# An attention layer's edge features are split into bf16 parts ahead of the layer, and VectorE's bookkeeping is spread over GpSimd, ScalarE and TensorE

**Profile.** How to read it: one execution, slowest core, us unless ns; L and a number is a source line. 1 busy time by engine, 2 the same in 40 slices (tenths; PEclk the granted TensorE clock), 3 DMA queues, 4 the chain that set the end, 5 groups by cost and what they waited for, 6 DMA issues and landing times.

```text
span 6342.7 us, 56660 instructions
## 1 busy us (share of the span) xinstructions
PE 2721.5 (43%) x13477; PEld 1920.8 (30%) x13478; DVE 3695.1 (58%) x4665; ACT 1289.9 (20%) x1247; POOL 4439.1 (70%) x3863
## 2 busy tenths in 40 slices
PE   3530000000000000002677777777777777777776
PEld 1110000000000000001455555555555555555555
DVE  8321111121122122233799998999899899888887
ACT  3540000000000000001222222222222222222322
POOL 0325777777777777756777777777777777777774
PEclk9999999999999999997888888988888888888888
DMA  5891000000000000000000000000000000000000
GB/s 156 276 295 12 7 7 7 7 7 7 7 7 7 7 7 7 7 8 10 10 10 10 10 10 10 12 10 10 10 12 10 12 10 9 12 12 10 12 12 5
DMA packets 143381, 168.16 MB, mean 27 GB/s; under 512 B 74019, under 2 KB 131624, under 8 KB 136855
## 3 DMA queue, kind: packets, MB, share of 16 engines
q0 software_dynamic: 124464, 57.87, 7.4%
q1 hardware_dynamic: 18865, 110.05, 5.3%
q10 hardware_dynamic: 32, 0.01, 0.0%
HBM read 72.16 MB, written 108.57 MB: 28 GB/s over the span
## 4 chain that ended last, share of the span: by engine, by line
DVE 18%; DVEq 16%; PE 12%; issue 5%; ACT 0%; POOL 0%; DMA 0%; ACTq 0%; POOLq 0%
DVEq L1087 6%; DVE stage L1040 4%; PE psS L494 4%; PE psS L489 4%; PE psW L483 3%; DVEq L1048 3%; DVE arena L1040 3%; DVE work L1061 2%; DVE stage L1090 2%; DVEq L1040 1%; DVE work L1004 1%; DVE work L1052 1%; DVE work L666 1%; DVEq L1060 1%; DVEq L212 1%
## 5 line engine op out<-in xcount | busy, mean ns | idle before, releaser
L319 POOL DMA_INDIRECT gath<-h_dram,hidx x1695 | 2233.3, 1318 | 509.3 <-issue 509.0
L319 POOL DMA_INDIRECT gath<-table,blkidx x1695 | 1647.8, 972 | 520.5 <-issue 509.6
L477 PE MATMUL psT<-identb,stage 128*100 128x128 bf16 x2448 | 210.9, 257 | 2426.6 <-POOL stage L373 2406.5
L494 PE MATMUL psS<-stage,ident 128*128 128x256 f32 x3390 | 967.2, 443 | 269.0 <-DVE stage L1090 268.7
L666 DVE TENSOR_TENSOR work<-gath 128x768 f32<-128x768 f32 x50 | 48.0, 960 | 1548.4 <-DMA gath<-table,blkidx 1548.4
L477 PEld LDWEIGHTS psT<-identb,stage 128*100 128x100 bf16 x2448 | 194.5, 157 | 2448.4 <-POOL stage L373 2371.8
L494 PEld LDWEIGHTS psS<-stage,ident 128*128 128x128 f32 x3390 | 731.6, 223 | 459.1 <-DVE stage L1090 337.4
L489 PE MATMUL psS<-arena,ident 128*128 128x256 f32 x3390 | 829.3, 382 | 0.0
L483 PE MATMUL psW<-wst,stage 100*128 100x256 bf16 x3390 | 578.8, 292 | 483.4 <-DVE stage L1040 264.8
L489 PEld LDWEIGHTS psS<-arena,ident 128*128 128x128 f32 x3390 | 605.1, 191 | 69.9
L630 ACT ACTIVATE arena<-arena x271 | 402.1, 1484 | 1041.7 <-DVE arena L1080 1041.7
(11 more groups left out here) (216 smaller groups left out, 2550.1 us busy)
## 6 DMA issues: line engine op xcount, KB each, us to landing
table<-arena SPq DMA_DIRECT2D x50, 1610.0 KB
gath<-table,blkidx POOLq DMA_INDIRECT x1695, 2.3
gath<-h_dram,hidx POOLq DMA_INDIRECT x1695
efp<-in_edge_attr SPq DMA_DIRECT2D x1, 12890.6 KB, 47.8
table<-arena SPq DMA_DIRECT2D x50, 186.9 KB
arena<-first_dram POOLq DMA_DIRECT2D x1, 915.5 KB, 11.7
info<-info_dram POOLq DMA_DIRECT2D x2, 432.0 KB, 6.5
arena<-in_dst,rowi POOLq DMA_INDIRECT x51, 7.3
```

What stands on the lines that cost most here:

```text
L319: pool.indirect_dma_start(out=gath[:, q, s, :], out_offset=None, in_=rows, in_offset=bass.IndirectOffsetOnAxis(ap=idx[:, q, s:s + 1].bitca ...
L477: last = nc.tensor.transpose(psTb[0:KE, t % 3, j, 0:GP], efs[:, 8 * t + j, :], identb[0:GP, 0:GP])
L494: nc.tensor.matmul(psS[0:GP, IO:2 * IO], ident[0:GP, 0:GP], prod[:, c0:c0 + IO], start=False, stop=False)
```

**Old kernel.**

| quantity | value |
|---|---|
| time, median of 3 runs (lowest to highest) | 6343.93 us (6341.2 to 6350.52) |
| profiled execution: time / span | 6344.42 us / 6342.7 us |
| busy over the span: VectorE, GpSimd, TensorE, ScalarE | 58%, 70%, 43%, 20% |
| first layer, 1700 to 2900 us: busy VectorE / GpSimd | 265.79 / 879.43 us of 1200 |
| attention layer, 4000 to 5000 us: busy VectorE / GpSimd / TensorE | 904.64 / 773.10 / 752.88 us of 1000 |
| attention layer, 5000 to 6000 us: busy VectorE / GpSimd / TensorE | 891.38 / 746.54 / 738.86 us of 1000 |

**Reference program.**

```python
def _L1_gnn_ref(feat, efeat, W_msg, b_msg, W_attn, b_attn, src, dst):
    w_m = (efeat @ W_msg + b_msg).reshape(E, in_f, -1)      # E x 16 x 16
    w_a = (efeat @ W_attn + b_attn).reshape(E, in_f, -1)
    h_src = feat[src][:, :, None]
    e1 = w_m * h_src
    e2 = w_a * h_src
    seg_max = jax.ops.segment_max(e2, dst, num_segments=N)
    ex = jnp.exp(e2 - seg_max[dst])
    denom = jax.ops.segment_sum(ex, dst, num_segments=N)
    attn = ex / denom[dst]
    ft = jax.ops.segment_sum(e1 * attn, dst, num_segments=N)
    return ft.sum(axis=1)
...
x = x + _L0_gnn_ref(layernorm_relu(x), ...)     # first layer
x = x + _L1_gnn_ref(layernorm_relu(x), ...)     # attention layer
```

**Change tried.**

- Edge features: during the first layer, chunks of 33 edges per partition are loaded, split into the six bf16 parts on VectorE (once after each of the 50 windows) and stored as rows of 100 bf16 values in HBM. In the attention layer one indirect DMA per window fetches finished rows; the split by ScalarE and GpSimd and the f32 copy in HBM go.
- Start positions, source indices and validity flags of the attention layer are computed on GpSimd. Source indices are stored as index + 1, and row 0 of the node features is the padding row.
- The old maximum is scaled by ScalarE; sums that are carried over are read from PSUM by ScalarE, scaled by GpSimd and added by TensorE with an identity matmul.
- VectorE takes the maximum over six edges in halves instead of with a strided reduction, and reads the final sums from PSUM.

```diff
+            def chunk_in(c, j):
+                sp.dma_start(efc[:, j, :, :].rearrange("p r d -> p (r d)"), efrows[:, c, :]).then_inc(m[f"efc_in{j}"], 16)
+
+            for j in range(2):
+                chunk_in(j, j)
+            def chunk_out(rows, j):
+                sp.dma_start(rows, ef6[:, j, :, :].rearrange("p r k -> p (r k)")).then_inc(m[f"ef6_out{j}"], 16)
+
+            with sp.Fori(0, ECH // 2 - 1) as t:
+                for j in range(2):
+                    sp.wait_ge(m["ef6_split"], t * 2 + (j + 1))
+                    chunk_out(ef6rows[:, ds(2 * t + j, 1), :].rearrange("p a n -> p (a n)"), j)
+                    sp.dma_start(efc[:, j, :, :].rearrange("p r d -> p (r d)"),
+                                 efrows[:, ds(2 * t + (j + 2), 1), :].rearrange("p a n -> p (a n)")).then_inc(m[f"efc_in{j}"], 16)
+            for j in range(2):
+                sp.wait_ge(m["ef6_split"], ECH - 1 + j)
+                chunk_out(ef6rows[:, ECH - 2 + j, :], j)
+            for j in range(2):
...
+            def edge_start(w, q):
+                g, _ = window(pool, w)
+                G.tensor_copy(winst[:, q, :].unsqueeze(1), info[:, ds(g, 1), 2 * D:2 * D + 2])
+                G.tensor_copy(winno[:, q:q + 1], tabs[0:GP, ds(w, 1)])
+                G.drain()
+                G.tensor_scalar(erem[:, q:q + 1], winno[:, q:q + 1], -float(S), winst[:, q, 1:2], ALU.mult, ALU.add)
+                G.tensor_scalar(winst[:, q, 0:1], winno[:, q:q + 1], float(S), winst[:, q, 0:1], ALU.mult, ALU.add)
+                G.tensor_scalar(ekeep[:, q:q + 1], winno[:, q:q + 1], 1.0, None, ALU.min)
+                G.drain()
+                G.tensor_scalar(ekeepbig[:, q:q + 1], ekeep[:, q:q + 1], -1.0, 2.0 * BIG, ALU.add, ALU.mult)
+                G.tensor_scalar(ebst[:, q:q + 1], winst[:, q, 0:1], float(E), None, ALU.min)
+                G.drain().then_inc(m["keep_ready"], 1)
+
+            def src_block(q):
+                pool.indirect_dma_start(out=blkidx[:, q, :], out_offset=None, in_=srcp_d.rearrange("(e a) -> e a", a=1),
+                                        in_offset=bass.IndirectOffsetOnAxis(ap=ebst[:, q:q + 1].bitcast(U32), axis=0)).then_inc(m["src_in"], 16)
+
+            def edge_rows(q):
+                pool.indirect_dma_start(out=efrow, out_offset=None, in_=ef6_d.rearrange("(e k) -> e k", k=KE),
+                                        in_offset=bass.IndirectOffsetOnAxis(ap=ebst[:, q:q + 1].bitcast(U32), axis=0)).then_inc(m["ef_in"], 16)
+
+            def edge_ids(w, q):
+                pool.wait_ge(m["src_in"], 16 * w + 16)
                 pool.sem_inc(m["passed"], 1)
...
-            edge_block(0, 0, first=True)
+                G.tensor_scalar(evalid[:], iotaf[:, 0:S], erem[:, q:q + 1], None, ALU.is_lt)
+                G.drain()
+                G.tensor_tensor(hidx[:, q, :], blkidx[:, q, :], evalid[:], ALU.mult)
+                G.drain()
+
+            def edge_valid(w, q):
+                pool.wait_ge(m["ef_in"], 16 * w + 16)
+                pool.sem_inc(m["passed"], 1)
+                G.tensor_scalar(efs[:, :, KE - 1], iotaf[:, 0:S], erem[:, q:q + 1], None, ALU.is_ge)
+                G.drain().then_inc(m["valid_in"], 1)
+
+            def carry_over(w, q):
+                pool.wait_ge(m["tot_done"], w + 1)
+                pool.wait_ge(m["c_ready"], w + 1)
+                G.tensor_tensor(carry.rearrange("p (a c) -> p a c", a=2), total.rearrange("p (a c) -> p a c", a=2),
+                                cfac[:, q, :].unsqueeze(1).to_broadcast([GP, 2, IO]), ALU.mult).then_inc(m["carry_done"], 1)
+
...
-            def residue(w):
-                pool.wait_ge(m["hi_done"], w + 1)
-                nc.gpsimd.tensor_tensor(efres, efin, efs[:, :, HI:HI + D], ALU.subtract).then_inc(m["res_done"], 1)
-
-            def last_part(w):
-                pool.wait_ge(m["mid_done"], w + 1)
-                nc.gpsimd.tensor_tensor(efs[:, :, LO:LO + D], efres, efs[:, :, MID:MID + D], ALU.subtract).then_inc(m["lo_done"], 1)
...
-                    pool.wait_ge(m["idx_ready"], k + 1)
                     pool.wait_ge(m["h_free"], k + 1)
                     pool.sem_inc(m["passed"], 1)
-                    residue(k)
-                    edge_block(k + 1, 1 - q)
...
+                            pool.wait_ge(m["mold_ready"], k + 1)
+                            pool.sem_inc(m["passed"], 1)
+                            edge_start(k + 1, 1 - q)
+                            src_block(1 - q)
+                        if b == 2:
+                            if q:
+                                edge_valid(k, q)
+                            else:
+                                with pool.If(i > 0):
+                                    edge_valid(k, q)
                     for b in range(MINH, NHW):
                         with pool.If(nh > b):
                             gather(h2_d, hidx, q, b, HALF, hgath)
+                    if q:
+                        pool.wait_ge(hgath[0], pool.snap(cum[0]) * (16 * HALF))
+                        pool.sem_inc(m["passed"], 1)
+                    else:
+                        with pool.If(i > 0):
+                            pool.wait_ge(hgath[1], pool.snap(cum[1]) * (16 * HALF))
+                            pool.sem_inc(m["passed"], 1)
+                    pool.reg_add(cum[q], cum[q], nh)
+                    edge_ids(k + 1, 1 - q)
+                    pool.wait_ge(m["efT_ps"], k * (S // 8) + (S // 8))
+                    pool.sem_inc(m["passed"], 1)
+                    edge_rows(1 - q)
+                    if q:
+                        carry_over(k - 1, 0)
+                    else:
+                        with pool.If(i > 0):
...
-            def close_sums():
+            def close_sums(w):
+                pe.wait_ge(m["carry_done"], w + 1)
+                nc.tensor.matmul(psS[0:GP, :], ident[0:GP, 0:GP], carry, start=False, stop=False)
                 nc.tensor.matmul(psS[0:GP, :], zero[:, 0:GP], zero[:], start=False, stop=True).then_inc(m["sum_done"], 1)
...
-            def split(w):
-                act.wait_ge(m["ef_in"], 16 * w + 16)
-                nc.scalar.copy(efs[:, :, HI:MID].rearrange("p s (t d) -> p s t d", d=D),
-                               efin.unsqueeze(2).to_broadcast([GP, S, 3, D])).then_inc(m["hi_done"], 1)
-                act.wait_ge(m["res_done"], w + 1)
-                nc.scalar.copy(efs[:, :, MID:LO].rearrange("p s (t d) -> p s t d", d=D),
-                               efres.unsqueeze(2).to_broadcast([GP, S, 2, D])).then_inc(m["mid_done"], 1)
-
...
-            split(0)
+            act.wait_ge(m["d_ready"], 1)
             copies(0, 0)
             with act.Fori(0, pairs) as i:
                 for q in range(2):
                     k = 2 * i + q
-                    split(k + 1)
-                    copies(k + 1, 1 - q)
+                    act.wait_ge(m["keep_ready"], k + 1)
+                    nc.scalar.activation(mold, mnew, ACT.Identity, bias=ekeepbig[:, q:q + 1],
+                                         scale=ekeep[:, q:q + 1]).then_inc(m["mold_ready"], 1)
                     _, nh = window(act, k)
                     nb = blocks(nh)
                     tb = act.snap(cumb)
-                    act.wait_ge(m["d_ready"], k + 1)
-                    nc.scalar.activation(cfac[:, q, :], diff[:, q, :], ACT.Exp).then_inc(m["c_ready"], 1)
+                    act.wait_ge(m["d_ready"], k + 2)
+                    nc.scalar.activation(cfac[:, q, :], diff, ACT.Exp).then_inc(m["c_ready"], 1)
...
+                            act.wait_ge(m["sum_read"], k + 1)
+                            nc.scalar.copy(total, psS[0:GP, :]).then_inc(m["tot_done"], 1)
+                    copies(k + 1, 1 - q)
                     with act.Fori(0, nh // 2) as b:
...
+            def split_chunk(t, j):
+                dve.wait_ge(m[f"efc_in{j}"], t * 16 + 16)
+                raw = efc[:, j, :, :]
+                V.tensor_copy(ef6[:, j, :, HI:MID].rearrange("p r (t d) -> p r t d", d=D),
+                              raw.unsqueeze(2).to_broadcast([PN, CHR, 3, D]))
+                V.drain()
+                tt(efres, raw, ef6[:, j, :, HI:HI + D], ALU.subtract)
+                V.tensor_copy(ef6[:, j, :, MID:LO].rearrange("p r (t d) -> p r t d", d=D),
+                              efres.unsqueeze(2).to_broadcast([PN, CHR, 2, D]))
+                V.drain()
+                V.tensor_tensor(ef6[:, j, :, LO:LO + D], efres, ef6[:, j, :, MID:MID + D], ALU.subtract)
+                V.drain().then_inc(m["ef6_split"], 1)
...
+                        with dve.If(i > 0):
+                            dve.wait_ge(m[f"ef6_out{q}"], i * 16)
+                            dve.sem_inc(m["passed"], 1)
+                        split_chunk(i, q)
 
             dve.wait_ge(m["blk_in"], pairs * 32 + 16)
             dve.sem_inc(m["passed"], 1)
-            window_start(0, 0, m["bst1_ready"])
...
-            def edge_ids(w, q):
```

(164 more changed lines are left out.)

61 lines of the change are left out of this document (21 added, 40 removed).

**After the run.** The edit cost 3.8% of the run time.

| quantity | before | after |
|---|---|---|
| time, median of 8 runs (lowest to highest) | 6347.27 us (6341.2 to 6350.68) | 6589.08 us (6581.43 to 6596.99) |
| ratio after / before, 95% interval | | 1.0383 [1.0372, 1.0394] |
| span of the profiled execution | 6342.7 us | 6585.6 us |
| start to first gather of the first layer | 543.7 us | 545.1 us |
| from there to first gather of the attention layer | 2344.9 us | 2392.6 us |

The kernel became 3.8% slower. Of the 243 us by which the span grew, 194 lie in the attention layer and 48 in the first layer with its end. A window of the attention layer went from 69.1 to 73.0 us.

A forecast was written before the change was run, and what follows sets the result against it. GpSimd was to become the attention layer's bound at 65.5 us per window, saving about 2 us each. The sum was 6344 - 100 + 25, about 6270 us; predicted 6265 us, range 6080 to 6420.

The forecast's parts named there:

- Which engine would be the bound: Attention layer: GpSimd becomes the bound at 65.5 us per window, since it can't follow VectorE's 59; about 2 us saved.
- What the new work costs on GpSimd: Attention layer: ten small instructions with drains, a table read and a 512-element multiplication cost GpSimd 5.5 us per window.
- the forecast's window of 65.5 us: GpSimd in the attention layer: 55 us of gathers, 4 of other transfers, 1 of reads, 5.5 of new work.
- The slow case that the forecast named: Small GpSimd instructions and drains cost 9 us, a window takes 69, splitting costs 1.5 us per window: about 6500 us.
- That GpSimd's small waits go: Attention layer: GpSimd loses two 1.69 us subtractions and about 4 us of waits for ScalarE and VectorE per window.
- What VectorE could do by itself: Attention layer: about 9 us per window leave VectorE, which could then run a window in 59 us.
- The charge for splitting the edge features: First layer: VectorE has room, but its two-operand instructions hold up gathers; 0.5 us a window, 25 us.
- The rival: Attention layer, from the follow-up runs: large feature rows and new waits between engines delay gathers; without GpSimd's bookkeeping still above 6520 us.

**Why the prediction was wrong.**

The forecast was 6265 us, faster by 1.3%; the kernel took 6589 us, slower by 3.8%.

**Main cause.** In the attention layer GpSimd became the bound, at 73.0 us per window in place of 69.1, because the bookkeeping that it took over costs some 13 us per window there, and about half of that is idle time at six drains (the instruction `G.drain()` of the diff, set between an instruction and one that reads its result). What it had to give was about 5 us per window of waits and the 3.4 us of two subtractions that left it. With the drains alone replaced by semaphores the kernel took 6297 us, 292 us less than the changed one; with the bookkeeping back on VectorE 6296 us. Either of the two undoes the loss and a little more, and with the drains replaced every instruction of the bookkeeping is still there.

**Which engine would be the bound: right.** The forecast said that VectorE's gain could not be used since GpSimd would set the pace. In the chain of work that ended last, between 3200 and 6300 us, GpSimd's gathers and issue time have 80% after the change, and VectorE's waits for gathers went from 81 to 470 us.

**What the new work costs on GpSimd: the step that failed.** The forecast charged 5.5 us per window for ten small instructions, their drains, a table read and a multiplication of 512 elements. The small instructions alone are busy for 253 us over 50 windows, 5.1 us per window, and the multiplication for 1.3 us, together more than the whole charge: undisturbed a 128x1 or 128x2 one takes 0.18 to 0.27 us, but those that ran beside VectorE's large instructions took up to 1.7 us. The drains cost 5.6 us per window on top (280 us less in the layer without them, over 50 windows). By the rows of the trace the new work and the idle time at its drains come to some 13 us per window. With these 8 us more than charged the forecast's window of 65.5 us becomes 73.5; 73.0 was measured. The forecast's sum has two slips that did not decide the outcome: 67 less 65.5 is 1.5 us, 75 us over the layer and not 100, and the layer's mean window before was 69.1 us, not 67. The slow case that the forecast named, 9 us for instructions and drains and 6500 us in all, was this mechanism, and still too cheap.

**That GpSimd's small waits go: right, and too little.** The two 1.69 us subtractions and about 5 us of waits per window did go. The new work filled them and 3.9 us more.

**What VectorE could do by itself: wrong in size.** The forecast put its window at 59 us. VectorE's busy time fell by 6.9 us per window, but with the bookkeeping left out of the loop altogether (every window then gathers the same nodes and edges) a window still took 66.8 us. The change also moved ScalarE's six copies of the transposed features, 5.6 us per window, behind the new maximum and the copy of the sums, right ahead of the exponentials. With the bookkeeping left out, VectorE then waited 2.3 us per window for exponentials and 6.0 us for TensorE's products of features and weights, and TensorE stood 5.8 us in its transposes for the copies. With the copies moved back ahead and the bookkeeping on VectorE the kernel took 6194 us, 2.5% less than the original and 103 us less than without the move. What went is the wait for exponentials, from 116 to 4 us over the layer; that for TensorE's products fell from 125 to 99. So a part of the expected gain was there, lost in an order of work that the forecast did not look at. What holds the rest of the wait for TensorE is open.

**The first layer: right in kind, too small.** The charge for splitting the edge features there was 25 us, 0.5 us per window; that layer and its end grew by 48 us. Its gathers went from 972 to 998 ns, 44 us over 1,695 of them. Leaving out the split's two subtractions brought them to 988 ns; the rest is not settled.

**The rival.** That large feature rows (1.2 MB per window) or the new waits between engines delay the gathers was the other reading. It does not explain the loss: the rows and the waits are all in the kernel whose drains alone were replaced, which took 6297 us, and the rows and most of the waits in the one with the bookkeeping back on VectorE, which took 6296 us.

**What to carry to other kernels.**

Before work is moved to an engine that is idle a quarter of the time, add up what its period holds without waits, here 64 of 69 us, and price each small instruction and each drain on that engine, beside the traffic that it will run in. On GpSimd, a semaphore raised by the instruction and waited for by its reader orders the two without waiting for the gathers ahead. Moving a copy behind a later wait also puts it ahead of what follows on its own engine, here the exponentials that VectorE waits for; look at who stands still until it is through.

**What the runs showed of the hardware.**

- A drain on GpSimd behind indirect DMAs is not short: 3.14 us in the window shown and 2.6 us on average ahead of the index product (132.1 us over 50). With a wait on the producer's semaphore the same gap was 0.18 us. The Trainium skill, page "GPSIMD Engine Reference", section "2.1 Instruction dispatch", asks for "a wait on the producer's completion semaphore" where a Pool instruction reads partitions that a different core of GpSimd wrote in the instruction before. No run here shows when that is needed; what such a wait costs, 0.18 us here, the traces show.
- A 128x1 or 128x2 instruction on GpSimd took 0.18 to 0.27 us undisturbed and up to 1.7 us when it ran beside VectorE's large instructions: one of 1.71 us lay for 1.67 us beside a 1536-element one with two inputs. Of two neighbours in a group, the flag for an old maximum (L395) has a mean of 848 ns over the layer, the start index right behind it (L396) 203 ns.
